# Column attention: value products in 32-column quarters of the array, with the sums in a bank of their own

## The diff under test

The banks are dealt anew: three single banks in a ring for the row maxima's scores, three for the transposed scores, one for outputs and one for sums. Each row-maximum reduction reads one bank (512 columns) instead of two. The value products take 32 columns of weights a head, so that the four heads write the four 32-row quarters of one bank; four more products with 32 columns of ones write the sums, already under the rows that they divide, into the other bank. The transfers of denominators and of the odd heads' outputs are gone. The scores for the maxima run one step (a head) further ahead, the order of the instructions on TensorE, ScalarE, VectorE and the DMA queue is changed to suit, and the value products stand at the end of each block.

```diff
--- before.py
+++ after.py
@@ -146,10 +146,10 @@
     STACK = 3 * ROWS
     NT = D // P
     QUAD = 4
+    RING = 3
     QUADS = TILES // QUAD
     NORM_STEPS = RSQRT_STEPS + 1
     SCALE = float(np.float32(1.0) / np.sqrt(np.float32(ROWS)))
-    PAIRED = (0, 1, 2, 3)
     x_t = row_major(x_in).rearrange("(t p) d -> p t d", p=P)
     ctx_t = row_major(ctx_in).rearrange("(t p) d -> t p d", p=P)
 
@@ -166,7 +166,7 @@
         q_nat = sb("q_nat", [P, 2, 2, D], F32R)
         k_stack = sb("k_stack", [STACK + 1, 3, HEADS, D], F32R)
         q_stack = sb("q_stack", [STACK + 1, 3, HEADS, D], F32R)
-        v_ones = sb("v_ones", [P, 2, NT, HEADS, 2 * ROWS])
+        v_nat = sb("v_nat", [P, 2, NT, P])
         probs = sb("probs", [P, 2, HEADS, D])
         maxima = sb("maxima", [P, HEADS, NT], F32R)
         stats = sb("stats", [P, 6])
@@ -176,20 +176,17 @@
         fence = sb("fence", [P, 1])
         tmp3 = sb("tmp3", [P, 3, QUAD])
         even = sb("even", [P, 2, D])
-        odd = sb("odd", [P, 2, D])
-        denominators = sb("denominators", [P, D])
+        denominators = sb("denominators", [P, 2, D])
         recip = sb("recip", [P, D])
         scaled = sb("share", [P, D])
-        ps_s = ctx.enter_context(nc.psum_tensor("ps_s", [P, NT, D], F32))
-        ps_st = [ctx.enter_context(nc.psum_tensor(f"ps_st{n}", [P, D], F32)) for n in range(2)]
+        ps_s = [ctx.enter_context(nc.psum_tensor(f"ps_s{n}", [P, D], F32)) for n in range(RING)]
+        ps_st = [ctx.enter_context(nc.psum_tensor(f"ps_st{n}", [P, D], F32)) for n in range(RING)]
         ps_od = [ctx.enter_context(nc.psum_tensor(f"ps_od{n}", [P, D], F32)) for n in range(2)]
 
         x_loaded = [sem(f"x_loaded{q}") for q in range(QUADS)]
         ctx_loaded = [sem(f"ctx_loaded{n}") for n in range(3)]
         stacked = [sem(f"stacked{n}") for n in range(3)]
         max_row = [[sem(f"max_row{n}_{h}") for h in range(HEADS)] for n in range(2)]
-        den_moved = sem("den_moved")
-        out_moved = [sem(f"out_moved{n}") for n in range(2)]
         moments, chain, xhat_ready = sem("moments"), sem("chain"), sem("xhat_ready")
         k_hi_ready, k_lo_ready = sem("k_hi_ready"), sem("k_lo_ready")
         q_hi_ready, q_lo_ready = sem("q_hi_ready"), sem("q_lo_ready")
@@ -258,7 +255,7 @@
             def move_max(t, h):
                 if t >= TILES:
                     return
-                sp.wait_ge(reduced, 2 * (HEADS * t + h) + 2)
+                sp.wait_ge(reduced, NT * (HEADS * t + h) + NT)
                 sp.dma_start(q_stack[STACK:STACK + 1, t % 3, h, :].bitcast(F32),
                              maxima[:, h, :].bitcast(F32)).then_inc(max_row[t % 2][h], 16)
 
@@ -274,16 +271,17 @@
             for h in every:
                 move_max(0, h)
             stack_q(1, every)
+            move_max(1, 0)
             for t in range(TILES):
                 load_ctx(t + 3)
                 stack_k(t + 2, every)
-                move_max(t + 1, 0)
+                move_max(t + 1, 1)
                 stack_q(t + 2, every)
-                move_max(t + 1, 1)
+                move_max(t + 1, 2)
                 if t % QUAD == 1:
                     load_x(t // QUAD + 3)
-                move_max(t + 1, 2)
                 move_max(t + 1, 3)
+                move_max(t + 2, 0)
                 if t == TILES - 6:
                     for n in raw:
                         sp.dma_start(raw[n][:], weights[n].rearrange("(k p) n -> p k n", p=P)
@@ -291,22 +289,6 @@
 
         @block.gpsimd
         def _(pool):
-            def move_denominators(t):
-                if t < 0:
-                    return
-                pool.wait_ge(evacuated, 2 * t + 2)
-                wait(pool, recip_done, 2 * t)
-                for h in range(HEADS):
-                    src = odd if h % 2 else even
-                    nc.gpsimd.dma_start(denominators[rows_of(h), :], src[rows_of(h ^ 1), t % 2, :]).then_inc(den_moved, 16)
-
-            def move_outputs(t):
-                if t < 0:
-                    return
-                pool.wait_ge(den_moved, 64 * t + 64)
-                for h in (1, 3):
-                    nc.gpsimd.dma_start(even[rows_of(h), t % 2, :], odd[rows_of(h), t % 2, :]).then_inc(out_moved[t % 2], 16)
-
             def k_lo(t):
                 if t >= TILES:
                     return
@@ -325,7 +307,6 @@
                 if t < 0:
                     return
                 pool.wait_ge(recip_done, 2 * t + 2)
-                pool.wait_ge(out_moved[t % 2], 32 * (t // 2 + 1))
                 wait(pool, x_added, t)
                 nc.gpsimd.tensor_tensor(scaled[:], even[:, t % 2, :], recip[:], ALU.mult).then_inc(scaled_done, 1)
                 pool.wait_ge(scaled_done, t + 1)
@@ -334,7 +315,6 @@
             nc.gpsimd.memset(k_stack[STACK:STACK + 1].rearrange("o n h d -> o (n h d)").bitcast(F32), -1.0
                              ).then_inc(preset, 1)
             pool.wait_ge(preset, 1)
-            nc.gpsimd.memset(v_ones[:], 1.0).then_inc(preset, 1)
             k_lo(0)
             q_lo(0)
             k_lo(1)
@@ -343,13 +323,9 @@
             q_lo(2)
             for t in range(TILES):
                 residual(t - 2)
-                move_denominators(t - 1)
-                move_outputs(t - 1)
                 k_lo(t + 3)
                 q_lo(t + 3)
             residual(TILES - 2)
-            move_denominators(TILES - 1)
-            move_outputs(TILES - 1)
             residual(TILES - 1)
 
         @block.scalar
@@ -385,9 +361,7 @@
                 n = v_item(t)
                 act.wait_ge(ring_filled, n + 1)
                 wait(act, pv_done, NT * (t - 1))
-                dst = bass.AP(tensor=v_ones[:].tensor, offset=v_ones[:, t % 2].offset,
-                              ap=[v_ones[:].ap[0], (4 * ROWS, 2 * NT), (3 * ROWS, 2), (1, ROWS)])
-                nc.scalar.activation(dst, ps_st[n % 2][:].rearrange("p (m o r) -> p m o r", o=2, r=ROWS),
+                nc.scalar.activation(v_nat[:, t % 2].rearrange("p m r -> p (m r)"), ps_st[n % RING][:],
                                      ACT.Copy, scale=c["gates"][:, 0:1]).then_inc(ring_read, 1)
 
             def exps(t, k, h):
@@ -395,7 +369,7 @@
                 act.wait_ge(ring_filled, n + 1)
                 if h == 0:
                     wait(act, pv_done, NT * t + k - 1)
-                nc.scalar.activation(probs[:, k % 2, h, :], ps_st[n % 2][:], ACT.Exp, scale=SCALE
+                nc.scalar.activation(probs[:, k % 2, h, :], ps_st[n % RING][:], ACT.Exp, scale=SCALE
                                      ).then_inc(ring_read, 1)
 
             def evacuate(t, dst, bank):
@@ -406,7 +380,6 @@
                     wait(act, scaled_done, t - 1)
                 nc.scalar.activation(dst[:, t % 2, :], ps_od[bank][:], ACT.Copy).then_inc(evacuated, 1)
 
-            act.wait_ge(preset, 2)
             k_hi(0)
             v_copy(0)
             k_hi(1)
@@ -419,6 +392,9 @@
             for t in range(TILES):
                 for k in range(NT):
                     exps(t, k, 0)
+                    if k == 1:
+                        evacuate(t - 1, even, 0)
+                        evacuate(t - 1, denominators, 1)
                     exps(t, k, 1)
                     if k == 2:
                         norm(t + 3)
@@ -426,15 +402,12 @@
                         q_hi(t + 3)
                     exps(t, k, 2)
                     exps(t, k, 3)
-                    if k == 0:
-                        evacuate(t - 1, even, 0)
-                        evacuate(t - 1, odd, 1)
                     if k == 1:
                         k_hi(t + 3)
                     if k == 2:
                         v_copy(t + 1)
             evacuate(TILES - 1, even, 0)
-            evacuate(TILES - 1, odd, 1)
+            evacuate(TILES - 1, denominators, 1)
 
         @block.vector
         def _(dve):
@@ -468,9 +441,9 @@
                 n = HEADS * t + h
                 if t >= 1:
                     dve.wait_ge(max_row[(t - 1) % 2][h], max_rows(t - 1))
-                for j in range(2):
-                    dve.wait_ge(s_done, 2 * n + j + 1)
-                    nc.vector.tensor_reduce(maxima[:, h, 2 * j:2 * j + 2], ps_s[:, 2 * j:2 * j + 2, :], AX,
+                for j in range(NT):
+                    dve.wait_ge(s_done, NT * n + j + 1)
+                    nc.vector.tensor_reduce(maxima[:, h, j:j + 1], ps_s[(NT * n + j) % RING][:], AX,
                                             ALU.max).then_inc(reduced, 1)
 
             def reciprocals(t, half):
@@ -478,9 +451,9 @@
                     return
                 cols = slice(D // 2 * half, D // 2 * (half + 1))
                 if half == 0:
-                    dve.wait_ge(den_moved, 64 * t + 64)
+                    dve.wait_ge(evacuated, 2 * t + 2)
                     wait(dve, scaled_done, t)
-                nc.vector.reciprocal(recip[:, cols], denominators[:, cols]).then_inc(recip_done, 1)
```

(64 more changed lines are left out.)

## What the kernel has to compute

```python
def _L0_xattn_ref(q, k, v):          # q = layernorm(x), k = v = ctx
    qh = q.reshape(b * h, d // h, m)             # 128 blocks of 32 x 512
    kh = k.reshape(b * h, d // h, -1)
    vh = v.reshape(b * h, c // h, -1)
    qk = jnp.einsum('bdm,bdn->bmn', qh, kh) * scale      # 512 x 512 a head
    sm = jax.nn.softmax(qk, axis=-1)
    ret = jnp.einsum('bmn,bcn->bcm', sm, vh)
    return ret.reshape(b, c, m)
...
x = x + jnp.tanh(g_xattn[0]) * _L0_xattn_ref(_layernorm(x), ctx_2048, ctx_2048)
```

## Baseline

| quantity | value |
|---|---|
| median of three runs | 2018.44 us |
| the profiled execution's own time / its span | 2015.7 / 2013.9 us |
| PE (matmul) busy, whole span | 1822.7 us (91%) |
| PEld (weight loads) busy | 1350.2 us (67%) |
| DVE / ACT / POOL busy | 67% / 38% / 31% |
| 100 us of the changed stage (300 to 400 us): PE / DVE / ACT / POOL | 95.04 / 76.64 / 65.64 / 44.53 us |
| granted TensorE clock there | 1.00 of full speed |
| last attention output product on POOL ends | 644.3 us |

### Profiler output for the unedited kernel

The page is one execution under the profiler, slowest core; times in us unless marked ns, Lnnn a source line. Parts: engine busy times, 40 slices in busy tenths (PEclk is TensorE's granted clock), DMA queues, the critical chain, the costliest instruction groups (busy, mean ns, idle before and its releaser), DMA issues. The chain is left out here.

```text
span 2013.9 us, 26787 instructions
## 1 busy us (share of the span) xinstructions
PE 1822.7 (91%) x9064; PEld 1350.2 (67%) x9064; DVE 1343.9 (67%) x2310; ACT 755.4 (38%) x1406; POOL 621.1 (31%) x544
## 2 busy tenths in 40 slices
PE   3999999999995899999999832999999999999996
PEld 1444444444442788988988731788888878888885
DVE  4677777777673788888888755666555555555553
ACT  2666666666663222222222210333333323232321
POOL 3344444444442000000000000324344434434342
PEclk9999999999998899999999955999999999999998
DMA  5455555544641101111011130324353333344232
GB/s 162 126 133 136 144 142 132 138 121 121 162 101 36 35 36 63 35 59 62 31 62 63 34 123 21 105 84 120 93 155 115 105 111 99 128 124 117 93 99 27
DMA packets 122994, 194.05 MB, mean 96 GB/s; under 512 B 34184, under 2 KB 34184, under 8 KB 122896
## 3 DMA queue, kind: packets, MB, share of 16 engines
q1 hardware_dynamic: 100880, 146.62, 24.7%
q0 software_dynamic: 13312, 29.38, 6.5%
q10 hardware_dynamic: 8704, 16.78, 2.2%
HBM read 104.36 MB, written 25.17 MB: 64 GB/s over the span
## 5 line engine op out<-in xcount | busy, mean ns | idle before, releaser
L473 DVE TENSOR_REDUCE maxima<-ps_s 128x2 fp32r<-128x1024 f32 x256 | 301.4, 1219 | 152.1 <-PE ps_s L527 152.1
L398 ACT ACTIVATE probs<-ps_st 128x512 f32<-128x512 f32 x512 | 286.0, 601 | 212.9 <-PE ps_st L536 201.7
L1444 POOL TENSOR_TENSOR w_lo<-w_raw,w_hi 128x512 fp32r<-128x512 f32 x128 | 222.8, 1741 | 427.5 <-ACT w_hi L1437 427.4
L547 PE MATMUL ps_od<-probs,v_ones 128*64 128x512 f32 x1024 | 250.1, 607 | 12.1 <-ACT odd L407 11.2
L1652 DVE CAST hidden_hi<-hidden 128x512 fp32r<-128x512 f32 x128 | 56.8, 444 | 304.2 <-ACT hidden L1602 155.3
L1602 ACT ACTIVATE hidden<-ps_h 128x512 f32<-128x512 f32 x128 | 76.6, 599 | 462.2 <-PE ps_h L1725 462.2
L1451 DVE TENSOR_TENSOR w_lo<-w_raw,w_hi 128x512 fp32r<-128x512 f32 x128 | 217.0, 1696 | 0.0
L1725 PE MATMUL ps_h<-rows_t_hi,w_hi 128*128 128x512 f32 x512 | 206.1, 403 | 4.7 <-issue 3.3
L536 PE MATMUL ps_st<-q_stack,k_stack 97*128 97x512 f32 x512 | 205.8, 443 | 4.6 <-ACT probs L398 2.2
L1725 PE MATMUL ps_h<-rows_t_lo,w_hi 128*128 128x512 f32 x512 | 203.8, 398 | 0.0
L1725 PE MATMUL ps_h<-rows_t_hi,w_lo 128*128 128x512 f32 x512 | 203.4, 397 | 0.0
(11 more groups left out here) (235 smaller groups left out, 3464.7 us busy)
## 6 DMA issues: line engine op xcount, KB each, us to landing
w_raw<-in_L_ffn_W SPq DMA_DIRECT2D x64, 1024.0 KB, 7.3
k_stack<-k_nat SPq DMA_DIRECT2D x128, 128.0 KB, 2.5
q_stack<-q_nat SPq DMA_DIRECT2D x128, 128.0 KB, 2.9
x_res<-in_x SPq DMA_DIRECT2D x8, 1024.0 KB, 5.6
ctx_nat<-in_ctx SPq DMA_DIRECT2D x32, 256.0 KB, 3.0
k_stack<-k_nat SPq DMA_DIRECT2D x128, 64.0 KB, 2.2
q_stack<-q_nat SPq DMA_DIRECT2D x128, 64.0 KB, 2.7
mem_raw<-in_ctx SPq DMA_DIRECT2D x16, 512.0 KB, 3.6
```

What stands on the lines that cost most here:

```text
L398: nc.scalar.activation(probs[:, k % 2, h, :], ps_st[n % 2][:], ACT.Exp, scale=SCALE).then_inc(ring_read, 1)
L473: nc.vector.tensor_reduce(maxima[:, h, 2 * j:2 * j + 2], ps_s[:, 2 * j:2 * j + 2, :], AX, ALU.max).then_inc(reduced, 1)
L547: mm = nc.tensor.matmul(ps_od[h % 2][col:col + 2 * ROWS, :], v_ones[:, t % 2, k, h, :], probs[:, k % 2, h, :], start=(k == 0), stop=(k == ...
L1444: self.nc.gpsimd.tensor_tensor(self.w1[1][:, r], self.raw(t)[0], self.w1[0][:, r], ALU.subtract).then_inc(self.w1_lo_done, 1)
```

## Measured

The kernel now needs 0.97% less time.

The changed kernel took 1998.51 us (median of four runs, 1996.87 to 2001.91), the one before 2017.65 us in the same comparison: a ratio of 0.9903, with a 95% interval of 0.9889 to 0.9917. That is 19 us less, half of the 38 us that were forecast. The profiled execution spans 1997.1 us against 2013.9.

What follows compares the result with a forecast made beforehand. The prediction took TensorE to bound the stage and summed 2018 - 49 (waits) - 4 (last transfer) + 10 (value instructions) + 5 (new stack waits) = 1980 us, with a range of 1958 to 2035.

Steps and rivals of the forecast that it cites:

- TensorE bounds the stage: Whole stage: TensorE is busy 95 of 100 us, one key block repeating every 4.25 us, 128 blocks in all.
- the forecast's 4.25: TensorE's key blocks: one repeats every 4.25 us, of which the value products fill 1.94.
- Sixteen value instructions cost hardly more than eight: Value products, each block: four quarters side by side take four 0.43 us intervals; 0.08 us more allowed, about 10 in all.
- the forecast's other side: Value products: only two run at once, 1.5 to 1.7 us more per block, about 2190 us; chance of slower overall 0.25.
- 49 us of waits go: TensorE's waits for exponentials and the odd-output bank: third ring bank and later value products remove about 49 us in 32 tiles.
- 5 us for new waits: Stacks for the next tile but one: wanted a quarter tile earlier, behind 16 issues of about 0.6 us; 5 us allowed.
- VectorE's average: VectorE, each tile: one-bank reductions, reciprocals and statistics make some 15 us, below TensorE's 17.
- 4 us at the end of the stage: Last tile: it loses the denominators' transfer, about 4 us of exposed time.
- Nothing behind the stage: After the stage: the forecast's sum has no term for time gained or lost there.

## Afterwards

### Why the prediction was right in direction and twice too large

The kernel became 19 us faster, not 38; the forecast of 1980 us had 1998.5 inside its range, by errors that partly cancel. The main cause of the measured gain is the value form without its transfers: put alone into the kernel before, it brought 14.1 us (2003.88 against 2018.01). Of the 12.5 us of this that its timeline shows, 9.6 are behind the last value product, not in the stream of products: 3.7 us for the transfers that the last sum waited for, and 5.9 us for a shorter `DRAIN` of GpSimd. The new banks and order alone, with the wide value products and the transfers kept, brought 4.9 us (2013.12 against 2018.01), though they were forecast to bring nearly all.

- **TensorE bounds the stage.** Right: it was busy 473.6 of 500 us before and 478.0 after. (One key block is 4.58 us on average, a quarter of an 18.30 us tile; the forecast's 4.25 is one of the shorter ones. Nothing hangs on it.)
- **Sixteen value instructions cost hardly more than eight, if four quarters run at once (10 us allowed).** Right in mechanism: a block took 1.85 us, before 1.87, so the 10 us were not needed. With the four heads squeezed onto two quarters the block took 3.56 us and the kernel 2197.54 us. That is also what the forecast's other side, 2190 us if only two products ran at once, would have looked like. The Trainium skill, TensorEngine Tiling (Array Packing), section Key Properties, says that different tiles of the array can load weights and multiply in parallel; the trace agrees, with loads in fours 0.43 us apart.
- **49 us of waits go.** This is the step that failed first: the term was twice too large. It added up three waits as if each would vanish and each was time of TensorE. The wait of the value transposes did vanish (9.2 us in 300); the one for the output bank did not (5.7 us before, 5.4 after), since by the code the copies moved with the products; loads of transposed scores still wait for exponentials (10.0 before, 9.1 after), and that wait was mostly hidden already: of 300 us TensorE itself stood idle 1.3 before these products. An undisturbed tile fell from 18.30 to 17.56 us, 24 us in 32 tiles, of which the value transposes' wait is 0.56 us a tile (9.2 us in 16.4 tiles). Even that needs the third bank: with the new order and only two banks for transposed scores the kernel took 2156.39 us.
- **5 us for new waits.** Too small, the second miss: 16.5 us came back. Six tiles, every fourth, gave 11 of them. There VectorE's chain of 13 small operations lies in front of the maxima that free the ring, and TensorE stops for 1.25 to 1.5 us; one of the six stops was followed by value products at half clock (1.2 GHz), and that tile took 21.0 us. The forecast compared VectorE's average, some 15 us a tile, with TensorE's 17 and did not look at one tile in four. Nor did it see that the new order puts the chain beside a subtraction of GpSimd: one operation of 0.17 us takes up to 1.27 us there, until GpSimd is done. In the kernel with only the banks and the order changed the chain had the same place, but GpSimd did not compute then; the operation took 0.17 us, and three such tiles were 0.46 us long instead of 1.51. With the chain moved behind the next head's maxima, where it met no work of GpSimd either, a tile of 19.07 us fell to 17.96 and the kernel took 1994.06 us. Of the other 5.5 us, 2.7 are one tile in which ScalarE waited for a context load and half clock followed, and 2.8 are waits for the stack of the tile after next, now wanted earlier. The latter grew when the chain was moved: the loads' waits from 23.7 to 33.9 us, TensorE's own from 2.0 to 8.8.
- **4 us at the end of the stage.** The term itself was right (10.9 us to 7.2), but it was not all. The next stage began 6.26 us after the last sum before, 0.35 after. These 5.9 us the forecast did not have. They are the `DRAIN` with which GpSimd's program for the stage ends, 7.27 us before and 1.36 after. With the transfers put back into the changed kernel the 6.26 us returned; with one transfer early in the stage they did not (0.45 us).
- **Nothing behind the stage.** About 3 us were lost there in the profiled pair. In the 10 us from 651 us the kernel before had a granted clock of 0.81, the one after, from 632 us, 0.50 (1.2 GHz all through); over the first 50 us of the next stage it was 0.85 and 0.78. With the value form alone it was 0.85 there too, and nothing was lost.

The two errors, 25 us too much for waits and 12 us too little for their successors, were partly made good by 10 us for value products that cost nothing and 6 us at the handover; that the total fell into the range owes something to this. What stays open: whether the long `DRAIN` comes from late transfers or from many, why GpSimd's subtraction holds the small VectorE operation, how the third bank would do with the old order, and why the clock differed after the handover.

### What to carry to other kernels

When waits are to be removed, follow each to its new releaser: one whose cause moves along with it (a copy placed with its products) stays, and a ring has to last for the longest run of work that its reader does in front of it, in the rarest iteration and not on average. Before a wait is put down to an engine's own work, compare the durations of its instructions with those of the kernel before: here a third of the chain was time in which VectorE was held. Products of 32 output columns can be split over the quarters of the array at no cost as long as no quarter gets more instructions than before, and that can save the moves which align their results. Look also behind the last product of a stage: transfers there cost their own chain, and the stage with 192 transfers of GpSimd's queue took 6 us more before the next one began.

### What the runs showed of the hardware

- Plain fp32 products of 32 columns, with 512 moving columns each, run on four quarters at the same time: 16 instructions go in four steps of 0.43 us, 1.85 us in all. The same 16 on two quarters take 3.56 us.
- A stage with 192 transfers on GpSimd's queue, up to its end, was followed by 6.26 us, in two kernels to the hundredth, in which no engine worked. GpSimd's closing `DRAIN` took 7266 ns in both, though the last transfer had landed 2.1 us before it began. With no transfers it took 1364 ns, with one early transfer 1459 ns.
- A VectorE operation on 128x4 elements that takes 0.17 us took 0.96 to 1.27 us when it started during a 128x512 subtraction of GpSimd, and ended with it: seven times in seven chains of the changed kernel. The maxima over 512 columns in PSUM were not held: over a hundred that started while GpSimd computed took 0.68 us, like the others.
- A maximum over 512 columns took 684 ns and over 1024 columns 1219 ns, so two small ones cost 149 ns more.
- The order made for three banks lost 3.2 us a tile with two at full clock, and another 3.1 us where the granted clock averaged 0.85.
